# Scaling attention's value blocks on VectorE alone, head by head, in a fused attention and mixture-of-experts kernel

## The diff under test

GpSimd scales no values any more. VectorE scales all sixteen blocks of a core, each in eight operations of 128x64 with one scalar per partition, in place of one operation of 128x512 with a broadcast factor (on either engine). In element 0 the first half is scaled in round 0, directly after the 13 steps that yield its factors and ahead of the rest of the round's work on VectorE; the second half of both elements is scaled at the end of rounds 5 and 6, and its factors are finished one round earlier in the queue.

```diff
-UNIT1_AT = (7, 8)
+UNIT1_AT = (5, 6)
...
 # VectorE, unit_v
                 dve.wait_ge(raw_done, upto(b, 2 * NB, m + 1))
-                blk = v_sb[:, k, half * T:half * T + T].rearrange("p (h d) -> p h d", d=DV)
-                tt(blk, blk, vn_y[:, k, half * 8:half * 8 + 8].unsqueeze(2).to_broadcast([P, 8, DV]),
-                   ALU.mult).then_inc(vn_done, 1)
+                dve.wait_ge(vn_step, upto(b, 2 * VN_STEPS, VN_STEPS * (half + 1)))
+                for h in range(HH * half, HH * half + HH):
+                    v_head = v_sb[:, k, h * DV:(h + 1) * DV]
+                    ins = v.tensor_scalar(v_head, v_head, vn_y[:, k, h:h + 1], None, ALU.mult)
+                ins.then_inc(vn_done, 1)
...
 # VectorE, light_work
-                if i in VN1_AT:
+                if i == VN1_AT[0]:
                     yield some_of(values_1, 7)
-                if i == UNIT1_AT[0]:
+                if i == VN1_AT[1]:
                     yield values_1
...
 # VectorE, rounds
                     if b == 0 and i == 0:
-                        braid(value_scales(0, 0), routing)
+                        braid(value_scales(0, 0), some_of(routing, VN_STEPS))
+                        for m in range(NB):
+                            unit_v(0, m)
+                        rest(routing)
...
                     rest(light)
+                    if i in UNIT1_AT:
+                        for m in range(2):
+                            unit_v(b, NB + 2 * UNIT1_AT.index(i) + m)
...
 # GpSimd
-            def unit_v(b, m):
-                ...
-                    if n in UNIT1_AT:
-                        for m in range(2):
-                            unit_v(b, NB + 2 * UNIT1_AT.index(n) + m)
-                    if b == 0 and n == 0:
-                        for m in range(NB):
-                            unit_v(0, m)
```

## The computation

```python
def _L0_attn_ref(tokens, Wqg, Wkv, Wout):      # 16 heads, 16 wide keys, 64 wide values
    qg = split_heads(tokens @ Wqg, HEADS)
    kv = split_heads(tokens @ Wkv, HEADS)
    queries, gates = (qg[..., :DIM_KEYS], qg[..., DIM_KEYS:])
    keys, values = (kv[..., :DIM_KEYS], kv[..., DIM_KEYS:])
    queries, keys, values = (l2norm(queries), l2norm(keys), l2norm(values))
    sim = jnp.einsum('bhid,bhjd->bhij', queries, keys)
    attn = jnp.square(jax.nn.relu(sim))
    aggr = jnp.einsum('bhij,bhjd->bhid', attn, values)
    out = tanh_norm(aggr) * jnp.tanh(jax.nn.silu(gates))
    b, h, n, d = out.shape
    out = out.transpose(0, 2, 1, 3).reshape(b, n, h * d)
    return out @ Wout
...
xn = _layernorm(x, axis=-1)                     # x: 16 x 512 x 256
x = x + _L0_attn_ref(xn, ...) + _L0_ffn_ref(xn, ...)   # 16 experts, top 4, 2 shared
```

## Baseline

| what | value |
|---|---|
| time, median of 3 runs | 385.05 us (lowest 382.97) |
| profiled execution, its own time | 382.29 us |
| span of its slowest core | 380.5 us (8 cores: 377.3 to 380.5) |
| TensorE matmul (PE) busy | 345.4 us, 91% |
| VectorE (DVE) busy | 266.7 us, 70% |
| ScalarE (ACT) busy | 245.3 us, 64% |
| GpSimd (POOL) busy | 93.1 us, 24% |
| GpSimd scaling of values, 12 blocks | 19.1 us, 1617 ns each |

### One profiled run, no edit

The page is one execution under the profiler, slowest core; times in us unless marked ns, Lnnn a source line. Parts: engine busy times, 40 slices in busy tenths (PEclk is TensorE's granted clock), DMA queues, the critical chain, the costliest instruction groups (busy, mean ns, idle before and its releaser), DMA issues.

```text
span 380.5 us, 5946 instructions; the slowest of 8 cores (377.3 to 380.5 us)
## 1 busy us (share of the span) xinstructions
PE 345.4 (91%) x2000; PEld 182.4 (48%) x2000; DVE 266.7 (70%) x559; ACT 245.3 (64%) x369; POOL 93.1 (24%) x77
## 2 busy tenths in 40 slices
PE   1999686879999899989999799999999999999984
PEld 1565232344555454535545663454444444555573
DVE  3586999968669886974559935457567766456783
ACT  3686758887898869697759225564564554555940
POOL 0041062111225211112122631211245211212182
PEclk9999969989999999999999989999999999999999
DMA  7949996712120641110236640111121211112121
GB/s 205 309 147 199 286 311 119 268 39 38 31 71 14 186 97 52 28 31 3 58 79 201 153 112 14 27 29 30 53 64 49 53 31 31 27 54 60 36 78 55
DMA packets 18109, 35.47 MB, mean 93 GB/s; under 512 B 2400, under 2 KB 9696, under 8 KB 16672
## 3 DMA queue, kind: packets, MB, share of 16 engines
q1 hardware_dynamic: 18080, 35.11, 34.5%
HBM read 29.72 MB, written 5.37 MB: 92 GB/s over the span
## 4 chain that ended last, share of the span: by engine, by line
issue 65%; POOL 20%; PE 5%; DVE 5%; DMA 2%; ACT 2%; POOLq 1%; SPq 0%; DVEq 0%; ACTq 0%
POOL hl L1414 10%; POOL v_sb L1407 5%; POOL qk_st L1424 3%; DMA id<-ident 2%; POOL sq_u L1424 1%; PE sim_pair L1452 1%; POOL sq_a L1424 1%; PE wk L1452 1%; ACT wa_h L1202 1%; PE acc L1452 1%; PE acc L1642 1%; DVE vn_a L604 1%; PE sim_pair L1515 1%; DVE wa_l L829 1%; DVE slots L817 0%
## 5 line engine op out<-in xcount | busy, mean ns | idle before, releaser
L1414 POOL TENSOR_TENSOR hl<-hf,hh 128x512 f16<-128x512 f32 x36 | 44.3, 1230 | 230.5 <-ACT hh L1255 230.5
L694 DVE TENSOR_TENSOR ring<-ring 128x1024 f32<-128x1024 f32 x48 | 61.4, 1279 | 48.9 <-ACT ring L1233 48.7
L1233 ACT ACTIVATE ring<-sim_pair 128x1024 f32<-128x1024 f32 x64 | 65.1, 1017 | 12.8 <-PE sim_pair L1539 6.5
L1452 PE MATMUL wk<-xh,slots 128*128 128x512 f16 x260 | 69.2, 390 | 0.3 <-DVE hf L713 0.3
L1561 PE MATMUL av<-ring,v_sb 128*64 128x512 f32 x256 | 62.2, 605 | 4.3 <-DVE ring L694 3.4
L1255 ACT ACTIVATE hh<-hf 128x512 f16<-128x512 f32 x36 | 22.5, 625 | 47.1 <-DVE hf L713 47.1
L1585 PE MATMUL acc<-slots,hh 128*128 128x256 f16 x144 | 39.7, 276 | 7.8 <-POOL hl L1414 6.1
L1587 PE MATMUL acc<-slots,hl 128*128 128x256 f16 x144 | 39.9, 277 | 0.0
L1586 PE MATMUL acc<-slots,hh 128*128 128x256 f16 x144 | 39.8, 276 | 0.0
L1452 PE MATMUL wk<-xl,slots 128*128 128x512 f16 x130 | 39.6, 387 | 0.0
L1452 PEld LDWEIGHTS wk<-xh,slots 128*128 128x128 f16 x260 | 23.2, 99 | 33.3 <-issue 12.4
(11 more groups left out here) (276 smaller groups left out, 622.1 us busy)
## 6 DMA issues: line engine op xcount, KB each, us to landing
comb<-comb_rows SPq DMA_DIRECT2D x32, 256.0 KB, 4.9
slots<-w_exp SPq DMA_DIRECT2D x6, 1152.0 KB, 15.6
comb<-head_rows SPq DMA_DIRECT2D x32, 128.0 KB, 3.1
qk_rows<-qk_st SPq DMA_DIRECT2D x12, 256.0 KB, 3.7
raw_wa<-wa SPq DMA_DIRECT2D x2, 1024.0 KB, 9.7
qt<-qk_rows SPq DMA_DIRECT2D x2, 1024.0 KB, 8.0
kt<-qk_rows SPq DMA_DIRECT2D x2, 1024.0 KB, 9.0
x_sb<-x SPq DMA_DIRECT2D x2, 512.0 KB, 8.4
```

Source lines behind the costliest of these rows:

```text
L694: tt(tiles, tiles, tiles, ALU.mult).then_inc(square_done, 2)
L1233: a(ring[:, 2 * s % NR_:2 * s % NR_ + 2, :], sim_pair[s % 2][:, :, :], ACT.Relu).then_inc(relu_done, 2)
L1414: tt(hl[:, n % 2, :], hf[:, n % 2, :], hh[:, n % 2, :], ALU.subtract).then_inc(h_lo, 1)
L1452: ins = mm(dst, w[k], xx[k], start=first and i == 0, stop=last and i == n - 1)
```

## A guess before measuring

VectorE was taken to bound the first element's start, TensorE later rounds. Round 0 +4.5, rounds 5 and 6 +1.5, handover -0.5 us: about +5.5 on 384.5, forecast 390 us, 385 to 396.

## Measured

Run time went up by 1.3%.

The changed kernel took 389.16 us (median of four executions, one of them in the chip's slower state at 413.80; the other three 388.21 to 389.37). Its ratio to the kernel before is 1.0126, 95% interval 1.0103 to 1.0150: slower by 4 to 6 us. Measured a second time the ratio was 1.0147 (1.0108 to 1.0187).

A forecast was written before the change was run, and what follows sets the result against it.

The forecast's parts named there:

- forecast sum of 5.5 us: Whole kernel: the terms for round 0, rounds 5 to 8 and the handover together add about 5.5 us to 384.5.
- Round 0, forecast +4.5: First element's start: four blocks add about 5.7 us to VectorE's full queue, GpSimd returns about 1.2, net +4.5 us.
- The price of a 128x64 operation: VectorE's new scaling: about 260 ns alone by interpolation, taken as 0.18 us each because independent neighbours overlap.
- The return from a quiet GpSimd: Round 0: the square takes the usual 1.28 us instead of 2.06, neighbours gain a little, together about 1.2 us.
- Handover, forecast -0.5: Between the elements: four blocks, 6.3 us before, should take about 0.7 us less, so -0.5 us.
- 1.4 us for eight small operations against 1.64 us for one broadcast operation: VectorE's cost per block: about 1.4 us in the new form against 1.64 us for the broadcast form.
- Rounds 5 to 9, forecast +1.5: Both elements: 2.8 us VectorE work each in rounds 5 and 6, mostly fitting its slack; +1.5 us for both.
- the statement that rounds 7 and 8 gain little: Rounds 7 and 8: losing GpSimd's blocks costs nothing and gains little; no size given.
- The rival of the forecast: Operations issue every 0.12 us, four blocks take 3.9, handover gains 2.4: 384 us or slightly less; no separate chance given.

## Looking back

### Why the total came out and the steps behind it did not

The main cause of the slower time: eight small operations a block take VectorE about twice as long as one broadcast operation (four blocks 5.29 us against 2.50 where GpSimd is idle), and this fell on the two places where VectorE sets the end. The first is round 0 of the first element. There the start of the hidden rows, which both kernels compute in the same order, fell back by 3.66 us against the kernel before. The second is the handover between the elements, where VectorE scales four blocks ahead of the last gated products, and the hidden rows fell back by 2.71 us more. With the four blocks of round 0 back on GpSimd the first step was -0.01 us, with the four blocks of the handover back in one operation each the second was +0.01 us, and with both undone the kernel took the time of the kernel before (ratio 1.0003, 0.9986 to 1.0021). With all blocks on VectorE, but in one operation each, the two steps were +0.86 and +0.03 us. So of the 6.3 us of steps in the trace, 2.8 in round 0 and 2.7 at the handover are the price of the small operations, and 0.9 is that of the move itself.

The changed kernel measured 389.16 us where 390 was forecast (385 to 396), 1.3% over the kernel before by the ratio. That the total came so near is in part luck: the forecast sum of 5.5 us stands against 6.3 us of steps, and its terms erred in both directions.

- **Round 0, forecast +4.5, measured +3.66: the mechanism was right, the size too large.** VectorE had no idle time from 52 to 74 us, so what came into its queue moved the end. The price of a 128x64 operation, 0.18 us when many follow each other, was 0.165, so 5.29 us and not 5.7. The return from a quiet GpSimd, taken as 1.2 us, was 1.62: the square went from 2.06 to 1.22 us and the 128x256 low half from 1.26 to 0.48.
- **Handover, forecast -0.5, measured +2.71: this is the step that failed.** It set 1.4 us for eight small operations against 1.64 us for one broadcast operation, read from the four blocks that ran at the handover, and so forecast the new form as the cheaper one. But those 1.64 us held a wait of 0.95 us for GpSimd, and the 1.4 us held none. Priced alike, the small operations are the dearer ones in either place: where GpSimd is idle 32 of them take 5.29 us against 2.50 for four broadcast operations, and at the handover, where GpSimd works through four subtractions of 1.2 to 1.6 us, 8.96 against 6.34. With GpSimd's four subtractions taken away the 32 took 5.29 us, as in round 0. The forecast had the right observation, a square of 2.06 us beside GpSimd and 1.28 otherwise, and did not apply it to the 1.64 us.
- **Rounds 5 to 9, forecast +1.5, measured -0.15 in both elements together.** Rounds 5 and 6 became later by 1.5 us in each element, twice the forecast. But the statement that rounds 7 and 8 gain little was wrong: they gave back 2.3 us in the first element and 0.8 in the second. VectorE's work there no longer stood beside GpSimd's scalings, 1.6 us each on average (a weight split of 128x1024 went from 1.93 to 1.27 us, a square from 1.83 to 1.23). Not all of the 2.3 us is that: with all blocks in one operation each, where rounds 5 and 6 of the first element cost nothing, rounds 7 and 8 gave back 0.54 us; the rest was probably delay made up again, which no run isolates. This error hid the one at the handover in part.
- **The rival of the forecast**, small operations every 0.12 us with a shorter handover and 384 us, did not come: they followed each other every 0.165 us even with GpSimd silent.

How VectorE loses time beside GpSimd is seen in single operations. At the handover four of the 32 small operations lasted 1.15 to 1.20 us, one beside each subtraction of GpSimd, and the other 28 lasted 0.24, as they do alone; that is 3.67 us of waiting. In the kernel before, each of the four broadcast operations lasted 1.64 us, and 0.69 alone, which with 2.50 us for four alone makes 3.84 us of waiting. So VectorE paid 0.92 to 0.96 us for each operation of GpSimd, whichever its own form, and the small operations lost no more by GpSimd than the wide ones.

The Trainium skill, "SBUF — State Buffer", section "Who interferes with whom", says that VectorE and GpSimd share one pair of ports as a lock that is held for a whole instruction, and that a scalar operation in its two-port mode and, where GpSimd reads SBUF, an operation with two inputs in SBUF contend for it. The trace agrees: the tensor-scalar form waited (0.24 us alone, up to 1.195 beside GpSimd), and so did the tensor-tensor form (0.69 alone, 1.64 beside). Which mode the small operations ran in, no run here shows.

The Trainium skill, "VectorE: DVE Perf Modes", section "Rules for kernel authors", advises for chained operations: "Minimize op *count*, not sems". The trace agrees for operations that follow one another: 4 x 8 operations on 64 columns took 5.29 us, 4 operations on 512 columns 2.50 us, for the same data and with GpSimd idle.

Open: with all blocks in the broadcast form on VectorE, the gain of 2.8 us in round 0 was lost again between rounds 3 and 4 on four of the eight cores. Just these four had a granted clock of 0.72 from 66 to 72 us, before the loss, where the other four had 1.00. On the slowest of them TensorE then waited 3.80 us for GpSimd's subtraction, against 2.24 us on one that lost nothing. Whether the clock was the cause or itself followed from a wait was not tried.

### What to carry to other kernels

Before an operation's duration is taken from a row as its own price, see what GpSimd does during that row: here 1.64 us was 0.69 us of work and the rest waiting. Compare two forms of an operation in the same surroundings, both with GpSimd idle or both beside it; here the difference was 2.8 and 2.6 us for four blocks, and only the mixed comparison gave it the wrong sign. When work is moved from GpSimd to VectorE, look at both kinds of stretches: where GpSimd falls silent VectorE's neighbours get faster (here by 1.6 us), and where GpSimd goes on, the moved work waits (here about 0.9 us for each operation of GpSimd).

### What the runs showed of the hardware that I had not expected

- The wait of VectorE for GpSimd came once for each operation of GpSimd and repeated closely: the 32 operations took 8.96 and 8.97 us at the handover on two chips, always with four long ones, and four broadcast blocks took 6.34, 6.34 and 6.35 us in three kernels.
- TensorE paid for a wait twice. In the kernel after, it stood still for 5.20 us in round 0, and its granted clock from 58 to 66 us was 0.57 of full speed, so mostly at the lower of its two levels of 1.2 and 2.4 GHz; eight value products took 3.68 us there and 1.94 us before. Since VectorE set the pace in that stretch, this cost no more: the next hidden row was late by 0.03 us more.

The value products in the kernel before, then the stretch in the kernel after (clock before DMA share):

```profile
56.38 1.94 PE L1561 MATMUL av<-ring,v_sb 128*64 128x512 f32 x8 [0.88 <-ACT rows_sb L1145]
...
58.00:66.00 8.00, 5.73 (x18) 1.44 (x19) 8.00 (x21) 3.34 (x6) 1.16 (x1) 0.57 0.53 144
```
